# A deeper staging ring, an even spread of weight chunks and earlier statistics in the attention stage of a fused attention and FFN kernel

## What was changed

The buffer that holds W_out's raw form at the start becomes a ring of eight chunk buffers. It serves all chunks of the magnitude sums and the ternary chunks of w1; the old ring of three serves the ternary chunks of w2 alone. The magnitude sums of w2 are spread over tiles 16 to 43, the ternary chunks of w1 over tiles 18 to 43, those of w2 over tiles 44 to 62. The statistics of two of a block's four tiles are made at the end of the block two before it, those of the other two between the scans of the block before it. ScalarE's work within a block gets another order. The last block is taken out of the loop and merged with the preparation of the first FFN tile; GpSimd no longer waits for all scratch stores before it reads the first tile back. Buffers that overlap in SBUF are laid out anew.

```diff
--- before.py
+++ after.py
+    ABS2, TERN1, TERN2 = (16, 44), (18, 44), (44, 63)
+    def spread(c, span):
+        return span[0] + (c * (span[1] - span[0])) // NCH
     def abs_chunks(t):
-        return range(2 * t, 2 * t + 2) if 2 * t < 2 * NCH else range(0)
-    def tern_tile(q):
-        return (20 if q < NCH else 41) + (21 * (q % NCH)) // NCH
+        return [c for c in range(2 * NCH)
+                if (c // 2 if c < NCH else spread(c - NCH, ABS2)) == t]
     def tern_chunks(t):
-        return [q for q in range(2 * NCH) if tern_tile(q) == t]
+        return [q for q in range(2 * NCH)
+                if spread(q % NCH, TERN1 if q < NCH else TERN2) == t]
+    NS1, NS2 = 8, 3
-    for t in range(NT):
+    for t in range(TERN2[0]):
         loads += [("abs", a) for a in abs_chunks(t)]
         loads += [("tern", q) for q in tern_chunks(t)]
-    SUMB = (4, 9)
+    SUMB = (4, 11)
-            wo_stg = sb("wo_stg", [128, DT * D], F32, st)
+            stg = [sb(f"stg{i}", [128, 1024], F32, st) for i in range(NS1)]
...
# gpsimd
-            for b in range(NBLK):
-                if b + 1 < NBLK:
-                    for t in range(TPB):
-                        stats1(TPB * (b + 1) + t)
-                for t in range(TPB):
-                    if b + 2 < NBLK and t == 0:
-                        load_x(TPB * (b + 2))
-                        load_x(TPB * (b + 2) + 1)
-                        load_x(TPB * (b + 2) + 2)
-                    if b + 2 < NBLK and t == 1:
-                        load_x(TPB * (b + 2) + 3)
-                    store_ao(TPB * b + t)
+            stats1(TPB)
+            stats1(TPB + 1)
+            for b in range(NBLK - 1):
+                n1 = TPB * (b + 1)
+                n2 = TPB * (b + 2)
+                stats1(n1 + 2)
+                stats1(n1 + 3)
+                if b + 2 < NBLK:
+                    load_x(n2)
+                    load_x(n2 + 1)
+                    load_x(n2 + 2)
+                store_ao(TPB * b)
+                if b + 2 < NBLK:
+                    load_x(n2 + 3)
+                store_ao(TPB * b + 1)
+                if b + 2 < NBLK:
+                    stats1(n2)
+                store_ao(TPB * b + 2)
+                if b + 2 < NBLK:
+                    stats1(n2 + 1)
+                store_ao(TPB * b + 3)
...
-            g.wait_ge(ao_st[0], 16 * (NT // 2))
-            g.wait_ge(ao_st[1], 16 * (NT // 2))
             load_xa(0)
+            stats2(0)
             load_xa(1)
-            stats2(0)
+            store_ao(NT - 4)
             stats3(0)
+            store_ao(NT - 3)
             load_xa(2)
             stats2(1)
+            store_ao(NT - 2)
             stats3(1)
+            store_ao(NT - 1)
...
# sync
             for n, (what, c) in enumerate(loads):
-                if n >= 3:
-                    before, c0 = loads[n - 3]
-                    if before == "abs":
-                        s.wait_ge(s_abs, c0 + 1)
-                    else:
-                        s.wait_ge(s_tern, c0 + 1)
+                if n < NS1:
+                    s.wait_ge(s_woc, n + 1)
+                elif loads[n - NS1][0] == "abs":
+                    s.wait_ge(s_abs, loads[n - NS1][1] + 1)
+                else:
+                    s.wait_ge(s_tern, loads[n - NS1][1] + 1)
                 src = w1_d if c < NCH else w2_d
                 cc = c % NCH
-                s.dma_start(wst[n % 3][:], src[:, 1024 * cc:1024 * (cc + 1)]
-                            ).then_inc(wst_ld[n % 3], 16)
+                s.dma_start(stg[n % NS1][:], src[:, 1024 * cc:1024 * (cc + 1)]
+                            ).then_inc(stg_ld[n % NS1], 16)
+            for c in range(NCH):
+                if c >= NS2:
+                    s.wait_ge(s_tern, NCH + c - NS2 + 1)
+                s.dma_start(wst[c % NS2][:], w2_d[:, 1024 * c:1024 * (c + 1)]
+                            ).then_inc(wst_ld[c % NS2], 16)
...
# vector
+            stats1(TPB)
+            stats1(TPB + 1)
             v.wait_ge(bout_ld, 16)
-            for b in range(NBLK):
+            for b in range(NBLK - 1):
...
-                for k in range(DT):
-                    if b + 1 < NBLK and k < TPB:
-                        stats1(TPB * (b + 1) + k)
+                scan(b, 0)
+                scan(b, 1)
+                stats1(n1 + 2)
+                scan(b, 2)
+                scan(b, 3)
+                stats1(n1 + 3)
+                for k in range(4, DT):
                     scan(b, k)
...
                 for tt in range(TPB):
...
-                    attn_out(ta)
-                    for q in tern_chunks(ta):
+                    attn_out(TPB * b + tt)
+                    for q in tern_chunks(TPB * b + tt):
                         if q == 0:
                             v.wait_ge(s_wic, DT)
                         if q == NCH:
-                            v.wait_ge(s_woc, DT)
+                            v.wait_ge(s_abs, 2 * NCH)
+                            v.wait_ge(s_tern, NCH)
                         ternary(q)
+                if b + 2 < NBLK:
+                    stats1(n2)
+                    stats1(n2 + 1)
...
             v.wait_ge(s_cst, 1)
+            scan(NBLK - 1, 0)
+            scan(NBLK - 1, 1)
+            scan(NBLK - 1, 2)
             residual(0)
+            for k in range(3, DT):
+                scan(NBLK - 1, k)
             r2_of(0)
-            residual(1)
-            scale3(0)
-            quant3(0)
+            for tt in range(TPB):
+                for q in tern_chunks(NT - TPB + tt):
+                    ternary(q)
+                attn_out(NT - TPB + tt)
+                if tt == 0:
+                    scale3(0)
+                if tt == 1:
+                    residual(1)
+                if tt == 2:
+                    quant3(0)
             r2_of(1)
...
# scalar (new order of a block)
+            for b in range(NBLK - 1):
+                n1 = TPB * (b + 1)
                 ch = [c for tt in range(TPB) for c in abs_chunks(TPB * b + tt)]
+                half = len(ch) // 2
+                gamma_u(b, 0)
+                gamma_u(b, 1)
+                ln1(n1)
+                gamma_u(b, 2)
+                ln1(n1 + 1)
+                gamma_u(b, 3)
+                gamma_u(b, 4)
+                if b == 0:
+                    for k in range(DT):
                         w_out_copy(k)
+                ln1(n1 + 2)
+                gamma_u(b, 5)
+                for c in ch[:half]:
+                    abs_sum(c)
+                gamma_u(b, 6)
+                ln1(n1 + 3)
+                gamma_u(b, 7)
+                evac(n1)
+                evac(n1 + 1)
+                for c in ch[half:half + 2]:
+                    abs_sum(c)
+                evac(n1 + 2)
+                for c in ch[half + 2:half + 3]:
+                    abs_sum(c)
+                evac(n1 + 3)
+                for c in ch[half + 3:]:
+                    abs_sum(c)
...
# scalar, the last block
+            gamma_u(NBLK - 1, 0)
+            gamma_u(NBLK - 1, 1)
             ln1_again(0)
+            for k in range(2, 6):
+                gamma_u(NBLK - 1, k)
             ln2(0)
+            gamma_u(NBLK - 1, 6)
+            gamma_u(NBLK - 1, 7)
+            centre(0)
             ln1_again(1)
-            centre(0)
             round3(0)
             ln2(1)
```

More of the change, by code:

```diff
@@ L146, in build_program @@
         lb = [None, None]
-        qd = [None, None]
+        r2 = [None] * 6
         xb[0] = sb("xb0", [128, D], F32)
@@ L151, in build_program @@
         cb = sb("cb", [128, D], F32)
[L152 to L157, removed]
+        y16 = sb("y16", [128, H], F16)
+        r2[5] = sb("r2_5", [128, D], F32)
         xb[1] = sb("xb1", [128, D], F32)
@@ L160, in build_program @@
         lb[1] = sb("lb1", [128, D], F32)
-        for i in range(1, 6):
+        for i in range(5):
             r2[i] = sb(f"r2_{i}", [128, D], F32)
         qdT = [sb(f"qdT{i}", [128, D], BF16) for i in range(2)]
-        y16 = sb("y16", [128, H], F16)
-        pad1 = sb("pad1", [128, 1024], F32)
+        qd = [sb(f"qd{i}", [128, D], BF16) for i in range(2)]
+        q16 = sb("q16", [128, D], F16)
+        pad1 = sb("pad1", [128, 1536], F32)
         hb = sb("hb", [128, H], F32)
@@ L188, in build_program @@
         x_ld = [S(f"x_ld{i}") for i in range(4)]
-        wst_ld = [S(f"wst_ld{i}") for i in range(3)]
+        stg_ld = [S(f"stg_ld{i}") for i in range(NS1)]
+        wst_ld = [S(f"wst_ld{i}") for i in range(NS2)]
         ao_st = [S(f"ao_st{i}") for i in range(2)]
@@ L408, in _ @@
             for k in range(DT):
-                s.dma_start(wo_stg[:, 1024 * k:1024 * (k + 1)],
-                            wout_d[:, 1024 * k:1024 * (k + 1)]).then_inc(wo_ld[k], 16)
+                s.dma_start(stg[k][:], wout_d[:, 1024 * k:1024 * (k + 1)]
+                            ).then_inc(wo_ld[k], 16)
             for n, (what, c) in enumerate(loads):
-                if n >= 3:
-                    before, c0 = loads[n - 3]
```

(85 more changed lines are left out.)

## The program it belongs to

```python
def _layernorm(x, eps=1e-5):
    m = jnp.mean(x, -1, keepdims=True); v = jnp.var(x, -1, keepdims=True)
    return (x - m) / jnp.sqrt(v + eps)

# attention layer: x (32, 2048, 1024), a linear recurrence along the sequence
def attn(x):
    u = jnp.einsum('bld,ed->ble', x, W_in) + b_in
    h_t = lam * h_(t-1) + gamma * u_t          # lax.scan, lam = exp(lambda_log)
    return jnp.einsum('bld,ed->ble', hs, W_out) + b_out + x

# FFN layer: w1 (4096, 1024), w2 (1024, 4096)
def _quant_weight(w):                          # ternary weights
    s = jnp.clip(jnp.mean(jnp.abs(w)), EPS, None)
    return jnp.clip(jnp.round(w / s), -1, 1) * s
def _quant_act(x):
    scale = 127.0 / jnp.clip(jnp.max(jnp.abs(x), -1, keepdims=True), EPS, None)
    return jnp.clip(jnp.round(x * scale), -128, 127) / scale
def _bitlinear(x, w): return einsum('bsi,oi->bso', _quant_act(x), _quant_weight(w))
def ffn(x): return _bitlinear(gelu(_bitlinear(x, w1)), w2)

x = x + _layernorm(attn(_layernorm(x)))
x = x + _layernorm(ffn(_layernorm(x)))
```

## Where the time went without the edit

| what | before |
|---|---|
| median of three runs | 2681.88 us (2679.49 to 2686.21) |
| profiled execution | 2676.78 us, span of its slowest core 2675.2 us |
| TensorE busy | 2371.5 us, 89% of the span |
| VectorE, ScalarE, GpSimd busy | 1544.2, 1262.8, 560.3 us |
| cost of one chunk's magnitude sum on ScalarE | 1145 ns |
| HBM read, written | 176.76 MB, 67.11 MB |

### Profiler output for the unedited kernel

One profiled execution on the slowest core, in us unless ns is written; L12 is line 12 of the kernel. 1 busy time (PEld: TensorE's weight loads), 2 busy tenths in 40 slices (PEclk: granted clock), 3 DMA queues, 4 the chain that ended last, 5 costly groups with the idle time before them and its releaser, 6 DMA issues.

```text
span 2675.2 us, 34098 instructions; the slowest of 8 cores (2655.7 to 2675.2 us)
## 1 busy us (share of the span) xinstructions
PE 2371.5 (89%) x10756; PEld 1278.1 (48%) x10756; DVE 1544.2 (58%) x2321; ACT 1262.8 (47%) x1163; POOL 560.3 (21%) x1225
## 2 busy tenths in 40 slices
PE   4878666678784999999999999999999999999995
PEld 3656444566663344444444444444444444444442
DVE  3354445667675665656656566565656656565641
ACT  5545333332422654555545555554555545455540
POOL 2121111222211122222222222222222222222110
PEclk9888778899897999999999999999999999999998
DMA  7645555536353534434344453444434344454421
GB/s 246 196 157 191 169 170 177 182 119 205 119 175 111 107 99 108 110 94 114 96 114 103 103 115 88 117 99 112 106 103 112 89 118 99 107 111 94 98 61 40
DMA packets 401251, 329.99 MB, mean 123 GB/s; under 512 B 341424, under 2 KB 341552, under 8 KB 401072
## 3 DMA queue, kind: packets, MB, share of 16 engines
q1 hardware_dynamic: 354560, 159.42, 26.5%
q0 software_dynamic: 46080, 167.79, 18.8%
q10 hardware_dynamic: 432, 0.60, 0.1%
HBM read 176.76 MB, written 67.11 MB: 91 GB/s over the span
## 4 chain that ended last, share of the span: by engine, by line
PE 75%; DMA 8%; issue 6%; DVE 4%; ACT 3%; POOL 3%; SPq 0%; DVEq 0%; ACTq 0%; POOLq 0%
PE psf L540 33%; PE psh L524 33%; PE psa L470 5%; PE psu L489 3%; DMA aoscr<-ao 3%; DMA wst<-w1T 2%; PE pst L459 2%; DMA wst<-w2T 2%; ACT gu L801 1%; DMA xr<-x 1%; POOL ve L269 1%; DVE bn L561 1%; DVE bn L562 1%; POOL rstd L273 1%; DVE w1q L592 0%
## 5 line engine op out<-in xcount | busy, mean ns | idle before, releaser
L524 PE MATMUL psh<-w1q,qdT 128*128 128x512 fp8e4 x4096 | 899.1, 380 | 37.9 <-DMA qdT<-qd 37.0
L540 PE MATMUL psf<-w2q,qhT 128*128 128x512 fp8e4 x4096 | 898.0, 380 | 11.4 <-ACT t L887 11.4
L524 PEld LDWEIGHTS psh<-w1q,qdT 128*128 128x128 bf16 x4096 | 401.5, 98 | 525.5 <-issue 45.3
L540 PEld LDWEIGHTS psf<-w2q,qhT 128*128 128x128 bf16 x4096 | 401.6, 98 | 497.7 <-issue 17.1
L871 ACT ACTIVATE hb<-psh,zerov,g 128x1024 f32<-128x1024 f32 x256 | 308.4, 1205 | 653.7 <-PE psh L524 653.7
L696 DVE TENSOR_REDUCE mxh<-hb 128x1 f32<-128x1024 f32 x256 | 310.5, 1213 | 213.8 <-ACT hb L871 213.6
L489 PE MATMUL psu<-lnT,winTr 128*128 128x512 f32 x1024 | 279.1, 432 | 144.8 <-ACT gu L801 142.7
L489 PEld LDWEIGHTS psu<-lnT,winTr 128*128 128x128 f32 x1024 | 212.1, 212 | 209.3 <-issue 162.7
L879 ACT ACTIVATE y<-hb,magic,a 128x2048 f16<-128x2048 f32 x128 | 261.1, 2087 | 78.5 <-DVE a L708 75.2
L470 PE MATMUL psa<-woutTr,yT 128*128 128x512 f32 x1024 | 256.6, 407 | 2.6 <-DVE yT L575 2.6
L727 DVE BATCH_NORM_STATS2 bnf<-psf 128x6 f32<-128x512 f32 x64 | 44.7, 699 | 358.2 <-PE psf L540 358.2
(11 more groups left out here) (75 smaller groups left out, 1900.4 us busy)
## 6 DMA issues: line engine op xcount, KB each, us to landing
xr<-x POOLq DMA_DIRECT2D x64, 512.0 KB, 5.9
wst<-w1T SPq DMA_DIRECT2D x64, 512.0 KB, 6.5
aoscr<-ao POOLq DMA_DIRECT2D x64, 512.0 KB, 6.2
wst<-w2T SPq DMA_DIRECT2D x64, 512.0 KB, 5.3
xb<-x POOLq DMA_DIRECT2D x64, 512.0 KB, 4.1
ab<-aoscr POOLq DMA_DIRECT2D x64, 512.0 KB, 4.8
y<-t POOLq DMA_DIRECT2D x64, 512.0 KB, 4.4
wi_stg<-winT SPq DMA_DIRECT2D x8, 512.0 KB, 17.2
```

Of the source, the lines that this page charges most:

```text
L524: mm = t.matmul(psh[q % 3][:, 512 * hf:512 * (hf + 1)], qdT3[ta % 2][:, j, :], w1q3[:, j, 1024 * c + 512 * hf:1024 * c + 512 * (hf + 1)], ...
L540: mm = t.matmul(psf[:, 512 * hf:512 * (hf + 1)], qhT3[ta % 2][:, i, :], w2q3[:, i, 512 * hf:512 * (hf + 1)], start=(i == 0), stop=(i == HT ...
```

## Timing with the edit

The edit saved 3.8% of the run time.

The changed kernel takes 2577.59 us (median of four runs, 2574.28 to 2586.4) against 2681.78 us in the same comparison: a ratio of 0.9615, interval 0.9588 to 0.9642, or 104 us less. The profiled execution took 2578.41 us, its slowest core 2576.9 us.

The account below looks back on a forecast made before the run. In the attention stage no engine was full and waits set the time; the FFN stage's 1813 us should stay. Savings of 65 + 35 + 18 = 118 us off 2682 gave 2564 us, range 2510 to 2620.

Parts of the forecast that it names:

- the hand-over: From last output product to first FFN product: preparing the first FFN tile inside the last block saves about 18 of 31 us.
- the three slow blocks: Attention blocks from 305.4 to 502.2 us: eight buffers and even spread nearly end ScalarE's chunk wait, some 65 us less.
- half a block ahead, that chain is gone: Other twelve attention blocks: earlier statistics free ScalarE's normalisation and the evictions behind it; 45 becomes 42, about 35 us less.
- what would stay: Attention blocks: VectorE's 51.5 us store wait stays; traffic reaches some 200 GB/s, so blocks near TensorE's 36 us are unreachable.
- The other side: All sixteen attention blocks: more traffic makes in-order queues wait, 54 us each, about 2700 us; slower by over 0.3% 0.07.

## Afterwards

### Why the direction and the size were right, and one of the three reasons was not

**The main causes.** About 41 to 43 of the 104 us come from the ring of eight buffers, about 48 from the new order of ScalarE's instructions, and about 10 from the new hand-over to the FFN stage, the last not clear of noise by the times alone. The even spread and the earlier statistics gave nothing measurable in time. This is the ladder of kernels, each with one more part: before 2679 to 2682 us; ring alone 2638.6; ring and spread 2639.0; with ScalarE's order 2590.7; with the earlier statistics too 2587.4 (ratio to before 0.9655, interval 0.9616 to 0.9693, against 0.9669, 0.9653 to 0.9686, without them); with the hand-over, the whole change, 2577.6. The forecast was 118 us: 65 for the three blocks in which sums and ternary chunks shared the buffers, 35 for the other blocks, 18 for the hand-over. In the two traces these stretches gave 59.5, 34 and 4.6 us.

**Right: chunk transfers held the three slow blocks, and buffers cure it.** The prediction put 65 us on these blocks, from 65.6 to 44 us each. In the changed kernel they take 45.6 us each, 59.5 us less in all, and ScalarE's 79.1 us of waiting for those chunks are gone. But the prediction gave the credit to eight buffers and the even spread together. The ring alone made the whole kernel about 41 us shorter with the chunks piled up as before, and took 39.8 us from the three blocks; the spread alone left it at 2679.9 us (ratio 0.9997): it took 22.9 us from the three blocks and gave 28.4 us back in the six after them. With three buffers shared in one order, a load can start only when the chunk three loads earlier has been consumed, and for a chunk of ScalarE's that one is often VectorE's, wherever the chunks lie. The chain of waits of the kernel before shows it (start us, us, what):

```profile
314.58 1.30 DVE w1q L595
315.94 5.94 DMA wst<-w2T
321.96 1.25 ACT wst L807 x2
```

VectorE ends a ternary chunk, the load of the next sum's chunk follows, and ScalarE, idle for 13.84 us, goes on when it has landed. Some 11 to 12 us of the gain in these blocks are not the ring's at all: they came with ScalarE's order (with ring and spread in place the three blocks went from 147.4 to 135.4 us).

**Wrong cause: "half a block ahead, that chain is gone".** The prediction read ScalarE's wait for the statistics correctly (153.2 us, though 45 of them lie in the three slow blocks themselves), but laid its cure, 35 us, to the earlier statistics. The cure is the order on ScalarE. With ring and spread in place, the new order alone took the kernel from 2639.0 to 2590.7 us with the statistics as before; adding the earlier statistics left it at 2587.4, no difference clear of noise; and the earlier statistics with the old order made it 2706.2 us, 67 us slower. The step that failed is "ahead": the statistics of two tiles were moved to the end of VectorE's block, but VectorE reaches that point, behind evictions and ternary chunks, just when it used to reach the first scan. In the changed kernel's trace those statistics run from 447.40 to 450.69 us and the scan starts at 450.65, so the first normalisation of a block still waits as long: 79 us in 14 blocks, 78 with the new order and the old statistics. Earlier in the program of a busy engine was not earlier in time. What did change is that the first scan stands behind two statistics instead of one, and that the fourth tile's statistics follow the fourth scan instead of standing ahead of it. In the old order this closes a chain: ScalarE turns from the fourth eviction straight to the fourth normalisation, but its statistics stand behind the fourth scan, which waits for that very eviction. In the kernel with the earlier statistics and the old order the fourth normalisation waits 4.6 us in each of 14 blocks, 65 us in all, where it waited for nothing with the old statistics; that is the size of the 67 us lost, though other waits moved too. In the new order the fourth normalisation stands three evictions further back, and does not wait for this.

What the order does: ScalarE works in order, so an eviction written behind a waiting normalisation waits too, and TensorE, with two PSUM buffers for this product, behind it. One more eviction ahead of the first normalisation lets TensorE do 32 matmuls instead of 24 before it stops. The second stands one eviction further back too, the third two and the fourth three, so that in the blocks without sums that were looked at (12 and 13) the rest of the product runs in one piece of 32, where TensorE stopped again in the old order. TensorE's waits for these evictions fell from 118.4 to 67.1 us between the two kernels (100 to 700 us). The order also moves the magnitude sums. In blocks 11 to 13, which hold no sums, it saved (139.7 - 130.0)/3 = 3.2 us a block; over blocks 0 to 10, with sums, (528.4 - 484.1)/11 = 4.0. So most of it is the place of the normalisations, and about 9 us may be the place of the sums. No run moves the sums or a single normalisation alone.

**Size of that term nearly right, by luck.** The blocks outside the slow three and the hand-over gained 25.2 + 12.8 - 4.0 (the start) = 34 us in the two traces, forecast 35. The 35 were laid to the earlier statistics, which gave nothing; the order of ScalarE's instructions brought them.

**Right: what would stay.** VectorE's wait for the scratch store was said to stay and fell only from 51.5 to 42.7 us. The traffic was put at some 200 GB/s a block; the rows of the mixed blocks show 200 to 203, and no block came near TensorE's 36 us: they take 41 to 47.

**Mis-sized: the hand-over, 18 us.** Against the kernel before, the stretch from block 14 to the first FFN product shrank by 4.6 us only. The gap itself did as forecast and better: the last W_out product ends at 759.35 us (752.94 + 6.41) and the first FFN product starts at 764.16, a gap of 4.8 instead of 31.2 us. But its work went into the last block, where VectorE has scans, ternary chunks, evictions and now the first FFN tile in one queue: from block 14's first W_out product to the last one's end the time grew from 50.5 to 72.3 us. With every other part of the change and the old hand-over the kernel took 2587.4 us, 10 us more, and the same stretch of its trace is 10.0 us longer (the intervals of the two ratios overlap). Why the old hand-over is 3 to 5 us longer in all experiments than in the kernel before (85 to 87 us against 81.7) stays open.

**The other side did not come.** The forecast's way to a slower kernel was contention: all blocks at 54 us. One kernel did reach 49 to 55 us a block, but by the order of instructions (earlier statistics, old order on ScalarE), with no more traffic than the other kernels: each moved 176.76 MB from HBM and 67.11 MB to it.

### What to carry to other kernels

On an in-order engine, put the short evictions that another engine waits for ahead of the instruction that will wait longest; here an order that keeps four normalisations of a block one to three evictions further back was worth 48 us, more than eight buffers instead of three. Before moving an instruction "earlier", look in the timeline when its engine will reach it: behind a long queue it may run at the same time as before, and its users may be worse off. When a ring of buffers serves two consumers in one order, spreading the load does not replace depth.

### What the runs showed of the hardware

GpSimd's part of the statistics, an operation of one element a partition, lasts longer when VectorE's scan runs. In the kernel with ScalarE's order and the old statistics (its lines of GpSimd, duration in ns as minimum, median, maximum; then VectorE's and GpSimd's timeline):

```profile
L275 POOL TENSOR_SCALAR ve<-mv x54: 226/1098/1105, 99.7 to 676.0; 128x1 f32<-128x1 f32 x54
```

```profile
624.14 1.28 DVE L586 TENSOR_TENSOR_SCAN yT<-lamx,yT,gu 128x512 fp32r<-128x512 f32 x1
624.35 1.10 POOL L275 TENSOR_SCALAR ve<-mv 128x1 f32<-128x1 f32 x1 [4.78 <-DVE mv L578]
```

The GpSimd operation begins 0.21 us after the scan and ends at 625.45 us, 0.03 us after the scan's end at 625.42; in the kernel with ring and spread the same operation, at 625.56 us with VectorE idle, took 0.23 us. So the chain from a statistic to its normalisation grows by about 0.87 us when a scan follows the statistic at once. The Trainium skill, page "SBUF — State Buffer", section "Summary: rules for kernel authors", says that where a VectorE instruction has two SBUF inputs while a GpSimd operation reads SBUF, the second one to issue blocks until the first finishes; the scan reads two SBUF operands, and this trace agrees: GpSimd's operation ends 0.03 us after the scan.
